# Layer-norm statistics taken tile by tile in the attention groups, scalings in single tiles, and two pieces of late work moved back

**Profile.** How to read it: one execution, slowest core, us unless ns; L and a number is a source line. 1 busy time by engine, 2 the same in 40 slices (tenths; PEclk the granted TensorE clock), 3 DMA queues, 4 the chain that set the end, 5 groups by cost and what they waited for, 6 DMA issues and landing times.

```text
span 720.9 us, 11913 instructions
## 1 busy us (share of the span) xinstructions
PE 629.1 (87%) x3851; PEld 259.9 (36%) x3864; DVE 516.7 (72%) x959; ACT 449.4 (62%) x609; POOL 321.6 (45%) x444
## 2 busy tenths in 40 slices
PE   4888999999999999999999996778899899998960
PEld 3622332332333323323323321133454456665420
DVE  2497888888888888888888898743638444444684
ACT  3553877877877878877877876664432367774000
POOL 5584326346346355355443403331734544430664
PEclk9856999999999999999999997689999999999995
DMA  8543254364364354363334320041895233342454
GB/s 289 175 124 95 71 153 139 83 169 132 86 168 130 93 163 129 93 162 108 108 94 129 108 89 30 31 109 49 201 223 125 51 113 117 118 114 78 147 174 146
DMA packets 65611, 88.61 MB, mean 123 GB/s; under 512 B 12576, under 2 KB 46112, under 8 KB 64528
## 3 DMA queue, kind: packets, MB, share of 16 engines
q1 hardware_dynamic: 60992, 69.64, 32.1%
q0 software_dynamic: 4560, 18.22, 11.0%
HBM read 63.75 MB, written 32.74 MB: 134 GB/s over the span
## 4 chain that ended last, share of the span: by engine, by line
PE 66%; DVE 13%; ACT 8%; issue 6%; DMA 4%; POOL 2%; another core or an unknown queue 0%; SPq 0%; POOLq 0%; ACTq 0%; DVEq 0%
PE PS L859 16%; PE PS L831 10%; PE PS L640 8%; PE PS L766 8%; PE PS L1489 6%; ACT E L845 5%; DVE MX L772 5%; PE PS L719 4%; PE PS L1067 4%; PE PS L1550 3%; PE PS L1317 3%; DVE ST L393 2%; DMA E<-scr_ys,SL 2%; PE PS L1447 1%; ACT BIG L508 1%
## 5 line engine op out<-in xcount | busy, mean ns | idle before, releaser
L772 DVE TENSOR_REDUCE MX<-PS 128x1 f32<-128x512 f32 x512 | 326.7, 683 | 53.9 <-PE PS L766 53.3
L845 ACT ACTIVATE E<-PS 128x1024 f32<-128x1024 f32 x256 | 259.5, 1021 | 80.3 <-PE PS L831 79.5
L859 PE MATMUL PS<-E,BIG 128*32 128x512 f32 x1024 | 140.4, 621 | 3.3 <-ACT E L845 3.2
L766 PE MATMUL PS<-BIG 53*128 53x512 f16 x512 | 123.1, 400 | 17.5 <-DVE MX L772 17.2
L831 PE MATMUL PS<-BIG 55*128 55x512 f16 x512 | 103.1, 398 | 24.2 <-ACT E L845 20.7
L674 POOL TENSOR_TENSOR ML<-BIG,ML 128x512 f32<-128x512 f32 x30 | 38.3, 1277 | 142.6 <-ACT BIG L650 142.6
L831 PEld LDWEIGHTS PS<-BIG 55*128 55x128 f16 x512 | 24.7, 93 | 169.6 <-ACT E L845 99.7
L650 ACT ACTIVATE BIG<-PS,BIG 128x256 f32<-128x256 f32 x64 | 36.1, 565 | 36.1 <-PE PS L640 29.5
L1424 POOL DMA_INDIRECT CT<-scr_yr,IX x39 | 37.0, 949 | 43.9 <-PE PS L1447 36.9
L1511 DVE SCALAR_TENSOR_TENSOR E<-WP,PS 128x352 bf16<-128x352 f32 x39 | 20.3, 521 | 50.4 <-ACT WP L1501 46.7
L1489 PE MATMUL PS<-BIG,CT 128*128 x312 | 54.2, 318 | 0.6 <-issue 0.4
(11 more groups left out here) (211 smaller groups left out, 850.8 us busy)
## 6 DMA issues: line engine op xcount, KB each, us to landing
scr_parts<-WP SPq DMA_DIRECT2D x96, 128.0 KB
BIG<-scr_parts SPq DMA_DIRECT2D x64, 192.0 KB
BIG<-in_we POOLq DMA_DIRECT2D x8, 1088.0 KB, 14.1
scr_u<-ML SPq DMA_DIRECT2D x32, 256.0 KB, 2.1
scr_ys<-XN SPq DMA_DIRECT2D x19, 256.0 KB
X<-in_x SPq DMA_DIRECT2D x8, 512.0 KB, 6.3
CT<-in_ctx SPq DMA_DIRECT2D x8, 512.0 KB, 5.9
ML<-scr_u SPq DMA_DIRECT2D x16, 256.0 KB
```

The source lines that it names most:

```text
L766: e.matmul(PS[:, yi[name] % 3, :], QK[rows, qb(u), 0, j0 + jj, 128 * tt:128 * tt + 128], QK[rows, qb(u), 1, j0 + jj, :], start=True, stop= ...
L772: e.tensor_reduce(MX[:, g % 2, c:c + 1], PS[:, yi[name] % 3, :], AX.X, ALU.max)\
L845: e.activation(E[:, st, 2 * jj:2 * jj + 2, :], PS[:, slot(name):slot(name) + 2, :], ACT.Exp, scale=1 / 1024).then_inc(s["rc"], 1)
L859: ins = e.matmul(PS[32 * hh:32 * hh + 32, AVB, :], VT[:, b % 2, st, 4 * (g % 4) + hh, :], E[:, st, hh, :], start=(st == 0), stop=(st == 3))
```

**Timings so far.**

| | before |
|---|---|
| median of 3 runs | 720.56 us |
| the profiled execution's own time | 722.7 us |
| its span in the trace | 720.9 us |
| PE busy | 629.1 us (87%) |
| VectorE (DVE) busy | 516.7 us (72%) |
| ScalarE (ACT) busy | 449.4 us (62%) |
| GpSimd (POOL) busy | 321.6 us (45%) |
| row maxima, L772, x512 | 326.7 us, 683 ns each |
| exponentials, L845, x256 | 259.5 us, 1021 ns each |

**Computes.**

```python
x = x + xattn(_layernorm(x), ctx, mask, mask, Wq, bq, Wk, bk, Wv, bv)   # 16 heads of 16
x = x + ffn(_layernorm(x), router_w, shared_gate, shared_up, shared_down, w_gate, w_up, w_down)

def _layernorm(x, axis=-1, eps=1e-05):
    m = jnp.mean(x, axis=axis, keepdims=True)
    v = jnp.var(x, axis=axis, keepdims=True)
    return (x - m) / jnp.sqrt(v + eps)

def ffn(x, ...):                       # 2048 rows of 512
    shared_out = sigmoid(flat @ shared_gate.T) * (flat @ shared_up.T) @ shared_down.T
    weights = softmax(flat @ router_w.T); top_w, top_idx = top_k(weights, 2)    # 8 experts
    he = sigmoid(flat @ w_gate[e].T) * (flat @ w_up[e].T)                       # bfloat16
    return x + shared_out + sum over the two chosen e of top_w * (he @ w_down[e].T)
```

**Patch.** The statistics of norms 8, 9 and 10 are no longer taken four in a row: each tile's has a place of its own in VectorE's queue (from 6.18 to 13.18, and one at 15.02) and is kept in a table of its own (STB). The root follows from them at 13.2, 13.8 and 15.04, before at 14.02, 14.40 and 14.80. The scalings of norms 8 and 9 on ScalarE stand as single tiles in its queue, before four in a row. The products with V of the last two groups (g >= 30) come 0.37 of a step later in PE's queue, behind the next scores. The load of expert 0 is issued at 15.6 instead of 15.3 and waits until the rows of maxima of the last group have landed. The rest is as before.

```diff
--- before.py
+++ after.py
@@ -135,6 +135,7 @@
         SL = sb("SL", [128, 2, 16], U32)
         ET = sb("ET", [128, NTILE], I32)
         RR1, NMR1 = (TB[:, i:i + 16].rearrange("p (a b) -> p a b", a=4) for i in (2016, 2032))
+        STB = TB[:, 0:72].rearrange("p (a k) -> p a k", a=12)
         ZC, ZI, ZO = TB[:, 2008:2012], TB[:, 2012:2016], TB[:, 2007:2008]
 
         PS = stack.enter_context(nc.psum_tensor("PS", [128, 8, T], F32))
@@ -372,15 +373,21 @@
 
 
 
-        def norm(n, tA, tP, tN):
+        def norm(n, tA, tP, tN, tiles=()):
             k = 2 if n < 8 else 4
-            x0 = 2 * n if n < 8 else 4 * (n - 8)
+            x0 = 2 * n if n < 8 else 4 * n - 32
 
             def first_three(e):
                 e.wait_ge(s["a"], 4 * (n - 7) - 1)
                 e.wait_ge(s["lnB"], n)
                 for i in range(3):
                     dch.step(e, e.bn_stats(ST6[:, i, :], X[:, x0 + i, :]))
+
+            def one_tile(i):
+                def f(e):
+                    e.wait_ge(s["a"], x0 + i + 1)
+                    dch.step(e, e.bn_stats(STB[:, x0 + i, :], X[:, x0 + i, :]))
+                return f
 
             def stage_a(e):
                 if n < 8:
@@ -389,10 +396,11 @@
                     e.wait_ge(s["a"], 4 * (n - 7))
                 if n:
                     e.wait_ge(s["lnB"], n)
-                for i in range(3 if n == 11 else 0, k):
-                    dch.step(e, e.bn_stats(ST6[:, i, :], X[:, x0 + i, :]))
+                if not tiles:
+                    for i in range(3 if n == 11 else 0, k):
+                        dch.step(e, e.bn_stats(ST6[:, i, :], X[:, x0 + i, :]))
                 for i in range(k):
-                    ins = e.bn_aggr(MV[:, i, :], ST6[:, i, :])
+                    ins = e.bn_aggr(MV[:, i, :], STB[:, x0 + i, :] if tiles else ST6[:, i, :])
                 ins.then_inc(s["lnA"], 1)
 
             def stage_p(e):
@@ -412,6 +420,21 @@
                     e.tensor_scalar(RR1[:, n - 8, :], rr, 1.0, None, ALU.add)
                 e.tensor_scalar(nmr, t, -1.0, None, ALU.mult).then_inc(s["lnB"], 1)
 
+            def normalise_one(i):
+                def f(e):
+                    if i == 0:
+                        e.wait_ge(s["lnB"], n + 1)
+                        if n == 8:
+                            e.wait_ge(s["mp"], yi["v", 15, 1] + 1)
+                            e.wait_ge(s["rp"], zi["k", 15, 1] + 1)
+                        else:
+                            e.wait_ge(s["rp"], zi["q", 15, 1] + 1)
+                    ins = e.activation(Y[n % 2][:, i, :], X[:, x0 + i, :], ACT.Identity,
+                                       bias=NMR1[:, n - 8, i:i + 1], scale=RR[:, n % 2, i:i + 1])
+                    if i == 3:
+                        ins.then_inc(s["xn"], 1)
+                return f
+
             def normalise(e):
                 e.wait_ge(s["lnB"], n + 1)
                 if n < 8:
@@ -419,14 +442,8 @@
                         e.wait_ge(s["rp"], zi["q", 2 * n - 3, 1] + 1)
                     dst = XN[:, n % 2, :, :]
                 else:
-                    if n >= 10:
-                        e.wait_ge(s["gu"], tuse[n - 10] + 1)
-                        e.wait_ge(s["yb"], n - 9)
-                    elif n == 8:
-                        e.wait_ge(s["mp"], yi["v", 15, 1] + 1)
-                        e.wait_ge(s["rp"], zi["k", 15, 1] + 1)
-                    else:
-                        e.wait_ge(s["rp"], zi["q", 15, 1] + 1)
+                    e.wait_ge(s["gu"], tuse[n - 10] + 1)
+                    e.wait_ge(s["yb"], n - 9)
                     dst = Y[n % 2]
                 for i in range(2 if n == 11 else k):
                     if n == 10:
@@ -452,7 +469,13 @@
                 dve.at(tN - .13 * dt_, other_half)
             dve.at(tA, stage_a)
             pool.at(tP, stage_p)
-            (dve if n == 10 else act).at(tN, normalise)
+            for i, t in enumerate(tiles):
+                dve.at(t, one_tile(i))
+            if n in (8, 9):
+                for i in range(4):
+                    act.at(tN[i], normalise_one(i))
+            else:
+                (dve if n == 10 else act).at(tN, normalise)
 
 
         DA = .2 * IT
@@ -860,14 +883,14 @@
                                        VT[:, b % 2, st, 4 * (g % 4) + hh, :], E[:, st, hh, :],
                                        start=(st == 0), stop=(st == 3))
                     ins.then_inc(s["av"], 1)
-                pe.at(t0 + (st + 1.25) * IT, av)
+                pe.at(t0 + (st + (1.62 if g >= 30 else 1.25)) * IT, av)
 
             def evac(e):
                 e.wait_ge(s["av"], 4 * g + 4)
                 if g >= 2:
                     e.wait_ge(s_u[g % 2], 16 * (g // 2))
                 e.activation(U[:, g % 2, :], PS[:, AVB, :], ACT.Copy).then_inc(s["ave"], 1)
-            act.at(t0 + 4.6 * IT, evac)
+            act.at(t0 + (4.85 if g >= 30 else 4.6) * IT, evac)
 
             def move(e):
                 e.wait_ge(s["ave"], g + 1)
@@ -1373,9 +1396,9 @@
             else:
                 choose()
                 route()
-        norm(8, 14.02, 14.05, 14.35)
-        norm(9, 14.40, 14.42, 14.70)
-        norm(10, 14.80, 14.85, 15.72)
+        norm(8, 13.2, 13.3, (13.66, 13.85, 14.1, 14.3), (6.18, 7.18, 8.18, 9.18))
+        norm(9, 13.8, 13.85, (14.52, 14.68, 14.85, 15.02), (10.18, 11.18, 12.18, 13.18))
+        norm(10, 15.04, 15.06, 15.72, (11.68, 12.68, 13.68, 15.02))
         norm(11, when(("T", 2, 1)) + .65 * dt_, when(("G", 1, 2)) + .9 * dt_, when(("G", 0, 0)) + .85 * dt_)
         rows_at = (15.06, 15.4, when(("T", 2, 1)) + .9 * dt_, when(("T", 3, 1)) + .9 * dt_)
         for blk in range(4):
@@ -1387,8 +1410,10 @@
         def early_expert(i):
             def f(e):
 
-                if i <= 2:
-                    e.wait_ge(s["rp"], zi["x", 31 if i else 29, 3, 1] + 1)
+                if i == 0:
+                    e.wait_ge(s_nl[1], 32 * 16)
+                elif i <= 2:
+                    e.wait_ge(s["rp"], zi["x", 31, 3, 1] + 1)
                 if i == 7:
                     e.wait_ge(s["fr0"], NU)
                     e.wait_ge(s["fr1"], NU)
@@ -1403,7 +1428,7 @@
                     e.wait_ge(s["av"], 4 * NG)
                 load_expert(i)(e)
             return f
-        pool.at(15.3, early_expert(0))
+        pool.at(15.6, early_expert(0))
         for n, i in enumerate((1, 2, 7, 6, 5)):
             pool.at(16.95 + n / 1000, early_expert(i))
         pool.at(when(("G", 3, 2)) + .3 * dt_, early_expert(4))
```

**After the run.** Run time went down by 1.8%.

The changed kernel takes 707.87 us, the median of 4 runs (706.99 to 709.63), against 720.58 us (720.54 to 721.38) for the kernel before: a ratio of 0.9824, 95% interval 0.9804 to 0.9845. It is 12.7 us faster. Its profiled execution has a span of 705.2 us, that of before 720.9 us.

A forecast was written before the change was run, and what follows sets the result against it. The prediction took VectorE's queue as the first bound where the change acts. Its terms, -9 - 2.9 - 2.5 + 3 + 1 = -10.4 us, gave 710.2 us, range 704.5 to 717.

The forecast's parts named there:

- the row of four on VectorE: Last attention groups: four statistics of one norm take 2.87 us, no maximum is taken meanwhile, PE idles 3.19 us.
- that term, 9 us: Last groups, 425 to 470 us: without the three bursts of statistics, 45 us become 33 to 37, 9 us gained.
- its steady share of 0.79: Last groups: ScalarE keeps its 29.7 busy us, which at its share in the steady attention fill 37 us.
- The cost of the added statistics in the steady groups, 3 us: Steady attention groups: twelve tiles' statistics of 0.7 us each are added; 3 of the 8.3 us counted as loss.
- The way to 726 us: Strongest opposite case: each statistic delays PE fully (+8.3), ScalarE -2, products gain nothing, loads collide (+2); chance of slower 0.08.
- the gain of 2.9 us: End of attention: expert load no longer runs against the transfer of the last maxima, for which PE waited 2.93 us.
- The products with V: 2.5 us in attention: Last eight steps: products placed behind the next scores shrink ScalarE's 1.59 us pauses between exponentials, 2.5 us gained.
- The give-back behind attention, 1 us: Stage after attention: the last unit's transfers and the later expert load may give back 1 us.
- the stage behind attention move forward whole: After attention: the stage is mostly PE's queue and so starts earlier as a whole, less perhaps 1 us.

**Why the prediction was right, and which of its terms were not.**

**The main cause of the measured 12.7 us is that VectorE no longer takes four statistics in a row in the last attention groups, but one at a time, eleven of the twelve in earlier groups.** The prediction said that the row of four on VectorE stops the maxima, that PE idles and its clock falls, and that this goes away. With the statistics alone put back in fours the kernel took 717.4 us (0.992 of before), against 707.9 and 708.0 us (0.982 and 0.977) for the changed kernel in two series; with the change of the norms alone, load and products with V as before, it took 706.6 us (0.977). Both halves of the move are needed: with the statistics early, but in rows of four, four and three, the last groups were as short as in the changed kernel, and the kernel took 715.8 us, as the rows cost 11 us where they then stood. PE had waited up to 3.2 us in one piece, and the last three intervals between groups had run at granted clocks of 0.78, 0.70 and 0.88, that is in part at 1.2 instead of 2.4 GHz. The same 204 matmuls now take 29.6 instead of 36.3 us, and PE idles 4.5 instead of 11.5 us. The Trainium skill's page "TensorE: Matmul & The Clock Gate", section "What's actually happening", has the throttled state as the default that activity releases; the trace agrees, with 1.00 where PE's pauses are gone. Whether the scalings had to leave their row as well is not shown: without the single statistics everything else in the change brought only 0.8 us in these intervals, but no run kept the scalings in a row beside single statistics.

**The size of that term, 9 us, was too small: it measured 12.9 us.** With the norms' change alone the three intervals took 34.87 us, before 47.79 us; the last 0.7 us of the changed kernel's 13.6 us there belong to the products with V. The step behind the forecast was that ScalarE could be filled only to its steady share of 0.79, which gave 37 us for a stretch of 45. In the changed kernel it is busy 0.83, 0.94 and 0.94 of the three intervals (10.21 of 12.30, 10.57 of 11.28, 9.95 of 10.57 us). So the steady share was no bound of ScalarE's. PE executes 80 to 84 matmuls per group in the steady part, projections of later units among them, and 68 in these intervals; that PE's larger load had set the share is argued from that.

**The cost of the added statistics in the steady groups, 3 us, was too large: it measured 0.2 us for eleven.** PE is busy 97% of that part, but the three banks of scores between PE and VectorE let PE run on while one maximum comes 0.7 us late. Only a row is longer than they reach: three statistics in a row cost 1.45 us in a steady group, four cost 4.7 to 4.9 us, in which the half clock behind the wait has a share (eight products with V at 1.93 instead of 1.06 us). The way to 726 us, with each statistic at its full 0.7 us, rested on that and fell.

**The load of expert 0: the gain of 2.9 us came, as 3.6 us, but not from its move.** The prediction put the end of PE's 2.93 us wait for the last maxima down to the later issue. With the norms' change alone, attention ended 17.89 us after the last group's maxima were copied, before 21.46 us. With only the load put back, attention ended just as early as in the changed kernel, and the routing began 3.2 us sooner (703.3 us, 0.975 of before): GpSimd's own queue had already put the load 4.35 us behind that transfer. The added wait did not wait, and the later place in the queue, behind a cast of 1.9 us, only made the load 1.8 us later. This step failed, though the sum was not hurt by it there. Where the statistics stood in fours again, GpSimd did wait 2.52 us for the maxima, and attention ended 16.15 us behind that copy, as in the changed kernel: the move had its use in the old order.

**The products with V: 2.5 us in attention, as predicted (2.46), and nothing of it at the end.** With them put back alone attention ended 2.46 us later, yet the routing began 2.5 us sooner, as the whole give-back was gone; the time was 707.0 us against the changed kernel's 707.9, too close to tell. The two small moves together cost 2.4 us from copy 28 (the copy of the fourth last group's maxima) to the routing: 100.9 us without them, 103.3 us with them.

**The give-back behind attention, 1 us, was mis-sized: it measured 4.9 us.** The prediction had the stage behind attention move forward whole, less 1 us for the last unit's transfers and the later load. It did not: the last unit's store now goes out 0.62 us behind a gather of 256 KB that the later load had held up, and takes 4.1 instead of 2.0 us. The root of norm 11 comes 2.4 us later after the end of attention, PE's wait for the last block grows from 2.5 to 4.9 us, and behind the longer wait the clock is 0.50. That the store is slowed by the gather is shown as far as six orders can show it (one of them executed twice):

| gather ahead of the store | store to the transfer that waits for it | PE's wait, then its turns |
|---|---|---|
| 0.62 us (changed) | 4.12 us | 4.93, 3.65 us |
| 0.63 us (changed, second execution) | 3.89 us | 4.56, 3.64 us |
| 0.77 us (statistics in fours, steady groups) | 3.74 us | 3.93, 3.65 us |
| 1.79 us (load put back) | 2.60 us | 2.67, 3.13 us |
| 2.53 us (norms alone) | 2.03 us | 2.50, 1.94 us |
| 2.74 us (products with V put back) | 2.02 us | 2.49, 1.94 us |
| 2.81 us (statistics in fours, last groups) | 2.02 us | 2.49, 1.94 us |

In the changed kernel the load has landed 1.1 us before that store goes out, and 1.1 to 3.5 us before it in the others, so of the two it is the gather that is still on its way.

The load in turn holds up the small store of reciprocals that the gather waits for. In the changed kernel this store was issued at 469.52 us, the load landed at 474.77, the store at 475.26, and the gather went out at 475.28; in all seven traces in which the load was still under way, the small store landed 0.5 to 0.7 us behind the load. Before, where the load was long over, the gather could go 1.42 us after the small store, here 5.76 us. No run removed the load. The Trainium skill's page "DMA: Bandwidth & Descriptors", section "Queues, rings and completion order", says that each DMA engine takes turns between the queues it has work for, a packet at a time. This trace does not show such turns here: SyncE's 256 KB store of the unit's first half was issued at 466.37 us, yet from 467 to 471 us all 71 packets were the load's, and SyncE's queue moved its first at 471.02 us.

In sum, by the marks: the -9 came as -12.9, the -2.9 as -3.6, the -2.5 as -2.5, the +3 as +0.2 and the +1 as +4.9, together -13.8 us against the forecast -10.4. The main mechanism was right, but that the total came this close is partly luck, as two errors of 3.9 us cancel. 710.2 us was forecast, 707.9 us measured; the timed gain, 12.7 us, lies 1.1 us off the marks' 13.8, less than one of the extras of 1.6 us that move about.

**What to carry to other kernels.**

Where one engine feeds another through a few buffers, the longest stretch of other work in its queue can count for more than the sum: eleven pieces of 0.7 us cost 0.2 us one at a time, and four in a row some 4.8 us. After moving one piece, check every engine's queue for what the move has already put right: here a load moved back for a collision that no longer happened cost 3.2 us in the trace. And an earlier end of a stage is worth only what the chain behind it (here store, reciprocals, gather, root, scaling) keeps of it.

**What was not expected of the hardware.**

The granted clock in front of the last block's turns: waits of PE of 2.48 to 2.50 us left the turns at full speed (1.94 us, four kernels); a wait of 2.67 us was followed by 3.13 us; waits of 3.93, 4.56 and 4.93 us by some 5 us at half speed (3.65 us of turns). So a wait that grew by 2.4 us cost 4.8 us. A wait of 1.68 us behind a row of four statistics was followed by half clock too (eight products with V at 1.93 instead of 1.06 us), so the length of the last wait alone does not decide it.

The groups' intervals repeat from execution to execution and from kernel to kernel to 0.1 us, apart from the parts that a kernel changes and from extras of 1.6 us that move about; with one of them the granted clock was 0.89 instead of 1.00 in 15 us. Their cause is open.
